# Reordering the opening of a fused graph-attention kernel, and the place of the flag read at its end

## What was changed

The second half of the weights and tiles 1 and 2 of adj are issued only when the first adj tile (and, for the weights, their first half) has landed; x_res is issued after the stack store. On VectorE the steps that make h stand ahead of those that use weights, and the low parts of the folded weights ahead of the ranks. On TensorE h is transposed ahead of the fold, fill_q(0, 0) ahead of the gathers, and 25 warm-up matmuls run in place of 11. ScalarE follows that order. SyncE reads the flag ahead of its wait for the outputs.

```diff
@@ -33,7 +33,7 @@
 SLOTS = TILES * CAP
 RING = 8
 HP = H // 2
-WARM_UP = 11
+WARM_UP = 25
 BLOCKS = TILES // 2
 
 
@@ -811,8 +811,10 @@
                 sp.dma_start(x_rows[:, tiles, :], x_by_tile[:, tiles]).then_inc(x_in[part], 16)
             sp.dma_start(wts[:, 0:WV], weights[:, 0:WV]).then_inc(wts_in, 16)
             sp.dma_start(rows_sb[:, :], bias_rows).then_inc(rows_in, 16)
+
+            sp.wait_ge(wts_in, 16)
+            sp.wait_ge(adj_in[0], 16)
             sp.dma_start(wts[:, WV:W_COLS], weights[:, WV:W_COLS]).then_inc(values_in, 16)
-            sp.dma_start(x_res[:, :, :, :], x_by_half).then_inc(x_res_in, 16)
 
             def step(s):
                 n = block_of(s, PROJECT)
@@ -827,11 +829,12 @@
                 if s == FIRST:
                     sp.wait_ge(stack_copied, 2)
                     sp.dma_start(stack_store, h_stack[:, :].bitcast(F32)).then_inc(stack_stored, 16)
+                    sp.dma_start(x_res[:, :, :, :], x_by_half).then_inc(x_res_in, 16)
             sp.wait_ge(stack_stored, 16)
-            sp.wait_ge(out_done, 16 * 2 * BLOCKS)
             sp.wait_ge(kinds_known, 1)
             with sp.If(sp.value_load(other_kinds[0:1, 0:1]) > 0):
                 dense_sync(sp)
+            sp.wait_ge(out_done, 16 * 2 * BLOCKS)
 
         @block.gpsimd
         def _(pool):
@@ -862,11 +865,13 @@
             nc.gpsimd.affine_select(out=groups[:, :], in_=groups[:, :], compare_op=ALU.is_ge, fill=0.0, base=P - 1,
                                     pattern=[[-GQ, GPT]], channel_multiplier=-1).then_inc(groups_ready, 1)
             nc.gpsimd.memset(w_halves[:, :, :, :], 0.0).then_inc(halves_zero, 1)
-            for t in range(1, 3):
-                load_adj(t)
             nc.gpsimd.tensor_scalar(sel[:, :, :].rearrange("p g (h q) -> p g h q", q=GQ),
                                     ident[:, :].rearrange("p (g q) -> p g q", q=GQ).unsqueeze(2).to_broadcast([P, GPT, H, GQ]),
                                     1.0, 0.0, ALU.mult, ALU.add).then_inc(sel_ready, 1)
+
+            pool.wait_ge(adj_in[0], 16)
+            for t in range(1, 3):
+                load_adj(t)
             pool.wait_ge(halves_zero, 1)
             pool.wait_ge(values_in, 16)
             nc.gpsimd.tensor_tensor(wp_bv[:, :, :], wp, bv_col.unsqueeze(2).to_broadcast([P, HP, D]), ALU.mult).then_inc(bias_products, 1)
@@ -1044,7 +1049,7 @@
 
                 if y == 0 and c == 0:
                     pe.wait_ge(stack_copied, 2)
-                    pe.wait_ge(folded, 3)
+                    pe.wait_ge(folded, 2)
                 bank = q_banks[c] if y == 0 else misc
                 if y >= 1:
                     use("misc", q_full_ready, 2 * q_fill(y, c) + 2)
@@ -1063,7 +1068,7 @@
 
                 if half == 0:
 
-                    pe.wait_ge(folded, 1)
+                    pe.wait_ge(folded, 3)
                 else:
 
                     pe.wait_ge(beta_picked, 1)
@@ -1213,6 +1218,13 @@
 
             pe.wait_ge(warm_ready, 1)
             keep_warm(WARM_UP)
+
+            pe.wait_ge(ident_ready, 1)
+            pe.wait_ge(h_lo, 2)
+            use("misc", stack_copied, 2)
+            for k in range(TILES):
+                last = pe.transpose(misc[:, :].bitcast(F16)[:, P * k:P * k + P], h_nl[:, k, :], ident_16[:, :])
+            last.then_inc(h_turned, 1)
             pe.wait_ge(wts_in, 16)
             fold_scores()
             pe.wait_ge(groups_ready, 1)
@@ -1220,21 +1232,15 @@
             count(0)
             fold_bias()
             rank(0)
-
-            pe.wait_ge(ident_ready, 1)
-            pe.wait_ge(h_lo, 2)
-            use("misc", stack_copied, 2)
-            for k in range(TILES):
-                last = pe.transpose(misc[:, :].bitcast(F16)[:, P * k:P * k + P], h_nl[:, k, :], ident_16[:, :])
-            last.then_inc(h_turned, 1)
-            gather_masks(0)
-            count(1)
+            fill_q(0, 0)
             for f in range(2):
                 gather_keys(0, f)
-            for c in range(HP):
+            gather_masks(0)
+            fill_q(0, 1)
+            count(1)
+            for c in range(2, HP):
                 fill_q(0, c)
-                if c == 0:
-                    rank(1)
+            rank(1)
             fold_constants()
             for f in range(2, 4):
                 gather_keys(0, f)
@@ -1387,17 +1393,19 @@
             for part, tiles in enumerate(halves):
                 act.wait_ge(h_ready, part + 1)
                 nc.scalar.activation(h_nl[:, tiles, 0:D], x_rows[:, tiles, :], ACT.Copy).then_inc(h_hi, 1)
-            high_weights(0)
-            high_weights(1)
             act.wait_ge(h_turned, 1)
             for j in range(2):
                 nc.scalar.activation(h_stack[:, M // 2 * j:M // 2 * j + M // 2],
                                      misc[:, :].bitcast(F16)[:, M // 2 * j:M // 2 * j + M // 2],
                                      ACT.Copy, scale=UNIT).then_inc(stack_copied, 1)
-            copy_masks(0)
+            high_weights(0)
+            high_weights(1)
+            act.wait_ge(folded, 3)
+            high_q(0)
             for f in range(2):
                 copy_keys(0, f)
-            for c in range(HP):
+            copy_masks(0)
+            for c in range(1, HP):
                 high_q(c)
             for f in range(2, 4):
                 copy_keys(0, f)
@@ -1659,50 +1667,50 @@
             dve.wait_ge(sums_ready, 4)
             nc.vector.tensor_scalar(row_var, square_sum, UNIT * UNIT / D, UNIT * UNIT * EPS, ALU.mult, ALU.add).then_inc(var_ready, 1)
 
+            nc.vector.tensor_tensor(both_halves[:, :], ident[:, D:P], ident[:, 0:D], ALU.add)
+            nc.vector.tensor_scalar(bqk[:, :], ident[:, 0:H], 0.0, None, ALU.mult).then_inc(heads_begun, 1)
+            dve.wait_ge(std_ready, 1)
+            nc.vector.reciprocal(row_rstd, row_std).then_inc(rstd_ready, 1)
+            dve.wait_ge(rstd_ready, 1)
+
+            for tiles in halves:
+                nc.vector.scalar_tensor_tensor(x_rows[:, tiles, :], x_rows[:, tiles, :], 0.0,
+                                               row_rstd[:, tiles].unsqueeze(2).to_broadcast([P, MT, D]),
+                                               ALU.max, ALU.mult).then_inc(h_ready, 1)
+            for part, tiles in enumerate(halves):
+                dve.wait_ge(h_hi, part + 1)
+                nc.vector.scalar_tensor_tensor(h_nl[:, tiles, D:P], h_nl[:, tiles, 0:D], -1.0, x_rows[:, tiles, :], ALU.mult, ALU.add)\
+                    .then_inc(h_lo, 1)
             dve.wait_ge(bq_zero, 1)
             dve.wait_ge(wts_in, 16)
             for a, rows in enumerate(both):
                 nc.vector.tensor_copy(bq_two[rows, :, a], bq_col[rows, :]).then_inc(bq_ready, 1)
-            nc.vector.tensor_tensor(both_halves[:, :], ident[:, D:P], ident[:, 0:D], ALU.add)
-            dve.wait_ge(std_ready, 1)
-            nc.vector.reciprocal(row_rstd, row_std).then_inc(rstd_ready, 1)
-            dve.wait_ge(rstd_ready, 1)
-
-            for tiles in halves:
-                nc.vector.scalar_tensor_tensor(x_rows[:, tiles, :], x_rows[:, tiles, :], 0.0,
-                                               row_rstd[:, tiles].unsqueeze(2).to_broadcast([P, MT, D]),
-                                               ALU.max, ALU.mult).then_inc(h_ready, 1)
-            nc.vector.tensor_scalar(bqk[:, :], ident[:, 0:H], 0.0, None, ALU.mult).then_inc(heads_begun, 1)
             dve.wait_ge(heads_begun, 2)
             for a, rows in enumerate(both):
                 nc.vector.scalar_tensor_tensor(bqk[rows, :].rearrange("p (c a) -> p a c", a=2)[:, a], bq_col[rows, :], QSCALE,
                                                bk_col[rows, :], ALU.mult, ALU.mult).then_inc(bias_products, 1)
-            for part, tiles in enumerate(halves):
-                dve.wait_ge(h_hi, part + 1)
-                nc.vector.scalar_tensor_tensor(h_nl[:, tiles, D:P], h_nl[:, tiles, 0:D], -1.0, x_rows[:, tiles, :], ALU.mult, ALU.add)\
-                    .then_inc(h_lo, 1)
+            low_weights(0)
             dve.wait_ge(consts_ready, 6)
             count_used(0)
-            take_ranks(0)
-            for f in range(3):
-                mark(0, f)
+            low_weights(1)
 
             dve.wait_ge(fold_ready, 2)
             nc.vector.tensor_scalar(q_bias[:, :], bias_bank, QSCALE, None, ALU.mult)
             nc.vector.tensor_scalar(q_bias_lo[:, :], bias_bank, QSCALE * UNIT, None, ALU.mult).then_inc(folded, 1)
-            mark(0, 3)
-            for a in range(2):
-                low_weights(a)
+            take_ranks(0)
+            for f in range(4):
+                mark(0, f)
+            low_q(0)
+            low_q(1)
             count_used(1)
+            low_q(2)
             take_ranks(1)
             for f in range(2):
                 mark(1, f)
-            for c in range(HP):
-                low_q(c)
-                if c == 1:
-                    dve.wait_ge(fold_ready, 3)
```

(15 more changed lines are left out.)

## The computation

```python
def layer(atom_embeddings, edges, Wq, bq, Wk, bk, Wv, bv, edge_bias, Wp, bp):
    B, M, D, H, NBT = (128, 128, 64, 8, 5)   # b, m come from the input: 8 graphs, 1024 nodes
    b, m, d = atom_embeddings.shape
    h = edge_bias.shape[1]
    q = (atom_embeddings @ Wq + bq).reshape(b, m, h, d)
    k = (atom_embeddings @ Wk + bk).reshape(b, m, h, d)
    v = (atom_embeddings @ Wv + bv).reshape(b, m, h, d)
    scores = jnp.einsum('bmhd,bnhd->bhmn', q, k) / jnp.sqrt(d)
    scores = scores + jnp.transpose(edge_bias[edges], (0, 3, 1, 2))
    scores = jax.nn.leaky_relu(scores, 0.2)
    scores = jnp.where((edges > 0)[:, None, :, :], scores, -1e9)
    attn = jax.nn.softmax(scores, axis=-1)
    out = jnp.einsum('bhmn,bnhd->bmhd', attn, v).reshape(b, m, h * d)
    return out @ Wp + bp

h = jnp.maximum(_layernorm(x, axis=-1), 0.0)     # x: (8, 1024, 64) f32
x = x + layer(h, adj, ...)                       # adj: (8, 1024, 1024) int32, 0 or 1, one in 128 set
```

## Baseline

| | us |
|---|---|
| time, median of 3 runs (lowest, highest) | 148.49 (148.45, 148.64) |
| the profiled execution: its own time | 148.39 |
| its span on the slowest core (first to last instruction) | 146.6 |
| spans of the 8 cores | 143.0 to 146.6 |
| busy in the span: PE, DVE, ACT, POOL | 125.8, 116.4, 95.9, 86.8 |

### Profiler output for the unedited kernel

The page is one execution under the profiler, slowest core; times in us unless marked ns, Lnnn a source line. Parts: engine busy times, 40 slices in busy tenths (PEclk is TensorE's granted clock), DMA queues, the critical chain, the costliest instruction groups (busy, mean ns, idle before and its releaser), DMA issues.

```text
span 146.6 us, 4092 instructions; the slowest of 8 cores (143.0 to 146.6 us)
## 1 busy us (share of the span) xinstructions
PE 125.8 (86%) x1349; PEld 112.5 (77%) x1349; DVE 116.4 (79%) x476; ACT 95.9 (65%) x266; POOL 86.8 (59%) x157
## 2 busy tenths in 40 slices
PE   7606979995988698999978999999999999999950
PEld 2106859884967687999868989999999999999650
DVE  1706478996999999998999888899989798997510
ACT  3333368995898368978958298889929976425400
POOL 6910101397886989898988977687852734541000
PEclk9999999999999999999999999999999999999995
DMA  5799940035042007200520270000000000000001
GB/s 87 137 176 198 205 164 7 0 44 106 0 89 60 0 0 104 46 0 4 88 55 4 19 129 22 0 0 4 2 8 17 0 2 0 4 5 18 2 12 26
DMA packets 3086, 6.77 MB, mean 46 GB/s; under 512 B 1266, under 2 KB 1522, under 8 KB 3058
## 3 DMA queue, kind: packets, MB, share of 16 engines
q0 software_dynamic: 1152, 4.19, 17.1%
q1 hardware_dynamic: 1906, 2.24, 6.3%
HBM read 9.84 MB, written 0.79 MB: 72 GB/s over the span
## 4 chain that ended last, share of the span: by engine, by line
PE 44%; DVE 25%; DMA 11%; issue 7%; POOL 5%; ACT 3%; SPq 1%; DVEq 0%; POOLq 0%
PE bank L1137 12%; DMA wts<-weights 7%; DVE w L1482 6%; PE bank L1120 6%; DMA adj_bf<-adj_both 4%; DVE onehot L1446 4%; PE bank L1156 4%; DVE w L1511 4%; PE bank L1027 3%; PE bank L1058 2%; PE bank L1092 2%; PE bank L1144 2%; PE bank L1090 2%; PE bank L1093 2%; POOL a_line L880 2%
## 5 line engine op out<-in xcount | busy, mean ns | idle before, releaser
L880 POOL TENSOR_SCALAR a_line<-w,a_bias 128x256 f32<-128x256 f32 x64 | 35.6, 556 | 21.7 <-DVE a_bias L1615 16.7
L1137 PE MATMUL bank<-nat_sb,pt 128*128 128x65 f32 x256 | 34.0, 276 | 2.4 <-DVE o_norm L1504 2.3
L1511 DVE SCALAR_TENSOR_TENSOR w<-w,shift,a_line 128x256 f32<-128x256 f32 x64 | 34.1, 536 | 0.6 <-POOL a_line L880 0.6
L1137 PEld LDWEIGHTS bank<-nat_sb,pt 128*128 128x128 f32 x256 | 31.1, 192 | 2.9 <-issue 2.8
L1482 DVE TENSOR_SCALAR_CACHE_REDUCE w<-bank 128x256 f32<-128x256 f32 x64 | 24.3, 416 | 1.6 <-PE bank L1093 1.5
L1092 PE MATMUL bank<-t_sb,q_hi 128*128 128x256 f32 x64 | 23.2, 365 | 0.0
L1284 ACT ACTIVATE t_sb<-bank 128x512 fp32r<-128x512 f32 x32 | 19.2, 608 | 5.6 <-PE bank L1110 5.5
L1321 ACT ACTIVATE pt<-bank 128x512 f32<-128x512 f32 x32 | 19.1, 598 | 5.3 <-PE bank L1120 5.2
L903 POOL TENSOR_TENSOR q_lo<-q_full,q_hi 128x256 fp32r<-128x256 f32 x24 | 18.7, 781 | 2.0
L1120 PE MATMUL bank<-ident,w 128*128 128x128 f32 x128 | 19.6, 275 | 0.0
L1093 PE MATMUL bank<-t_sb,q_lo 128*128 128x256 f32 x64 | 17.8, 279 | 0.0
(11 more groups left out here) (138 smaller groups left out, 263.0 us busy)
## 6 DMA issues: line engine op xcount, KB each, us to landing
adj_bf<-adj_both POOLq DMA_DIRECT2D x8, 512.0 KB, 6.9
wts<-weights SPq DMA_DIRECT2D x1, 516.0 KB, 10.4
stack_store<-h_stack SPq DMA_DIRECT2D x1, 512.0 KB, 2.6
wts<-weights SPq DMA_DIRECT2D x1, 386.0 KB, 13.8
x_rows<-x_by_tile SPq DMA_DIRECT2D x2, 128.0 KB, 3.1
x_res<-x_by_half SPq DMA_DIRECT2D x1, 256.0 KB, 17.0
out<-out_sb SPq DMA_DIRECT2D x8, 32.0 KB
rows_sb<-bias_rows SPq DMA_DIRECT2D x1, 0.4 KB
```

The source lines that it names most:

```text
L880: nc.gpsimd.tensor_scalar(a_line[:, i % 4, :], w[:, i, :], 5.0, a_bias[:, i:i + 1], ALU.mult, ALU.add)\
L1137: last = pe.matmul(sums_bank(p)[:, u, :], pt[:, p % 2, u, k, :], nat_sb[:, p // PPT % 2, group(p, u), k, :], start=(k == 0), stop=(k == 1))
L1511: nc.vector.scalar_tensor_tensor(w[:, i, :], w[:, i, :], shift[:, i:i + 1], a_line[:, i % 4, :], ALU.add, ALU.max).then_inc(y_ready, 1)
```

## Forecast, written ahead of the run

No engine is full in the opening, which waits for the first half of the weights. 148.5 - 3.6 (2.2 from loads, 1.4 from folds) - 0.9 (flag read) = 144.0 us, between 142.4 and 146.6.

## Timing with the edit

Run time went up by 3.8%.

The changed kernel took 153.68 us (median of 4 runs, 152.9 to 154.96) against 148.47 (4 runs): ratio 1.0377, 95% interval 1.0285 to 1.0469. By the ratio it is slower by about 5.6 us (5.2 us between the two medians), where 4.5 us less were forecast. The profiled execution took 153.3 us, with a span of 151.6 us on core 4.

What follows compares the result with a forecast made beforehand.

Steps and rivals of the forecast that it cites:

- the pipeline behind the folds would be shifted whole: Pipeline after the opening: moves earlier whole with pick_beta, about 3.6 us, as adj tile 3 is loaded by a step.
- this way, at half a microsecond of delay and 149.0 us: Opening: slow warm-ups delay transposes, adj tile 1 lands late, pipeline starts half a microsecond later; 149.0 us; slower given 0.06.
- the faster one as won for the whole opening: TensorE in the opening: with 25 warm-ups reaching to about 9 us, the folds run at the 2.4 GHz level.
- The weights were to land 2.2 us earlier: Opening loads: x, first weights and adj tile 0 are in at about 10.0 us instead of 12.2.
- h itself was ready as forecast: VectorE and ScalarE in the opening: h is split and ready to be transposed near 10 us.
- The rates of before, 87, 137 and 176 GB/s: Opening loads: the page's rates, at which the first 1.28 MB are in at about 10.0 us.
- The folds were to be 1.4 us shorter: TensorE's folds in the opening: 2.88 us before, 1.4 us less at the faster clock level.
- The flag read was worth about 0.9 us: End of the kernel: the flag read overlaps the outputs' flight, worth about 0.9 us by estimate.

## Afterwards

### Why the prediction was wrong

The forecast was 144.0 us and the kernel took 153.68 against 148.47 before, slower by 5.6 us by the ratio of 1.0377. Two causes make up that loss: a tile of adj that lands late, and a slower clock of TensorE behind the gaps in which it stands idle.

- **The main cause is adj tile 1, which now lands late.** The step that failed is that the pipeline behind the folds would be shifted whole. The forecast took the move of the loads as a gain for the weights and never set the new landing of tile 1 against the new time at which its keys are counted. On the slowest core the tile was issued at 11.84 us instead of 5.62 and was in at 23.07, after 3.73 us of waiting; before, its count ran at 19.81 us without a wait. With all loads put back the ratio fell from 1.0377 to 1.0137, 3.6 us of the 5.6. Putting back the issue of adj tiles 1 and 2 alone gave the same within the noise, 1.0106. The forecast had named this way, at half a microsecond of delay and 149.0 us, and priced it too low. It left out what the trace shows: a held-back load starts on empty engines (DMA share 0.00 up to 14.5 us, 2.9 us after the first of these issues) and then shares them with the second weights, the stack store, x_res and tile 2 (share 0.98 to 1.04 from 15 to 23 us).
- **With the old order the same loads cost less.** Put into the kernel before they gave a ratio of 1.0103, 1.5 us. TensorE waited for the tile there on all eight cores, but it came at 18.6 to 19.5 us. The times alone do not settle this, as 3.6 and 1.5 us differ by less than the uncertainty of 2.5 us; the landing times do show it. With the old order the stack store is issued at 15.0 us or later, and in the changed kernel at 11.0 to 13.2 us, just behind the tile. That this store is what holds the tile back was not tried.
- **The second is the clock behind the gaps.** The forecast saw the 1.2 and 2.4 GHz levels and took the faster one as won for the whole opening. The new order lets TensorE idle, at the count of tile 1 for its landing and around the ranking of that tile for VectorE. After that the granted clock was 0.50 from 24 to 34 us on the slowest core, where the old order had matmuls at the faster level from 24.1 us. On two other cores it was at 0.50 from 11 and 14 us on, before the wait, and stayed there past 30 us. With all loads put back six of the eight cores still had such a slow stretch behind the ranking, one of them after gaps of 0.95 and 0.74 us; from the count to the first scores of the pipeline it was 9.4 to 11.1 us on these six and 8.0 on the other two. With eight spare matmuls in those gaps no core had one before 34 us, and it was 7.8 to 8.7 us on all. In time, spare matmuls in the gap around the ranking, with the old loads, took the ratio from 1.0137 to 0.9988 (2.2 us). Spare matmuls there and ahead of the count, in the full change, took it from 1.0377 to 1.0237 (2.1 us). Each of these two differences is hardly larger than its uncertainty of 1.9 and 1.8 us; they agree with each other. So as measured the clock costs the same with either set of loads, and the loads cost the same without the spare matmuls (3.6 us) as with them (3.7 us).
- **The weights were to land 2.2 us earlier.** They came 0.8 us earlier on the slowest core, at 11.4 us; h itself was ready as forecast, and its transposes began at 9.72 us. The rates of before, 87, 137 and 176 GB/s, were not kept: the three slices after moved 80, 138 and 129. And it was the slowest core alone that was read: in the execution before, five of the eight cores had started their fold of the weights by 9.2 us. In the changed order the fold stands behind the transposes, at 9.4 to 10.4 us on six cores, later than on any of those five.
- **The folds were to be 1.4 us shorter.** On six of the eight cores this came nearly as forecast: they took 1.60 to 1.66 us, where 2.88 was the usual time before. On the slowest core they took 2.38 us, only 0.5 us less: the clock fell to 0.53 in the stretch from 12 to 13 us, within the fold. With 11 warm-ups in place of 25 the folds took 2.89 us on all cores and the changed kernel 153.51 us, so the shorter folds had no effect that the time shows.
- **The flag read was worth about 0.9 us.** From the last output issue to the end of the span it is 2.9 us on the mean of the cores and was 3.7, so 0.7 us (from the unrounded means): this step held. It was read from traces and not run alone, but the kernel with the old order and the new loads, which reads the flag late, has between 3.5 and 3.6 us, and the changed kernel with all loads put back, which reads it early, 2.9.

The fall of the clock agrees with the Trainium skill, TensorE: Matmul & The Clock Gate, section "HAM oscillation — how this bites in real kernels", which describes a kernel that waits for a DMA between bursts of matmuls and starts each burst at the slow clock. The trace agrees, with 0.50 granted behind the wait of 3.73 us. The next section there, "A second HAM failure mode: psum-queue depth-cycling", tells of a clock that goes up and down when TensorE often idles for a moment between groups of matmuls. The gaps of 0.95 and 0.74 us around the ranking resemble that, but here they are two single waits for VectorE and no cycling through banks.

The Trainium skill, DMA: Bandwidth & Descriptors, section "Anatomy of one DMA — SWDGE (gpsimd) path", gives about 2.0 us as the fixed cost of one DMA and puts most of it behind the last byte. The slowest core here differs: 2.7 us passed between the issue of the tile, at 11.84 us, and the first traffic, at about 14.5 us. On the two cores that issued it first, at 10.8 to 10.9 us, it was less than 1 us. The measurement decides, and it says that the time before the first byte varied from core to core.

With the old loads and the gap filled the time is the same as before (0.9988, 0.9940 to 1.0035), though in the two profiled executions the first scores come 0.7 us earlier on the mean of the cores and the end 0.7 us sooner after the outputs. In those two executions the gain is there in full: the mean span is 143.6 us for 145.0. But the profiled execution of the kernel before was one with late weights on three of its cores (11.2 to 12.7 us); over all executions of that comparison the mean spans are 143.8 and 144.2 us. So most of the lead in that pair of traces comes from a slow execution of the kernel before, which is luck.

What stays open: why of the 0.7 us of the flag read only about 0.35 us is left in the mean spans over all executions, why the DMA engines start two to three microseconds after the issue on some cores and less than one on others, and whether the early stack store is what holds tile 1 back beyond 19.5 us.

### What to carry to other kernels

Before a load is held back to clear the way for another, write down when its first reader will want it. Count with idle DMA engines at the start (here less than one to three microseconds, by core) and with everything else that is released at the same moment. When work is reordered on a half-idle engine, look for the new gaps on TensorE and price the slower matmuls behind each gap as well as the gap. Where the metric is the slowest of 8 cores, read the landing times on all of them: in one execution of the kernel before, the fold of the weights started at 7.8 us on one core and at 12.7 us on another.

### What was unexpected of the hardware

- In one execution a gap of about 1 us was followed by a lower clock on one core and not on another: in the new order with all loads put back, core 0 (one gap, 0.94 us) kept 0.91 to 1.00, and core 1 (gaps of 0.95 and 0.74 us) went to 0.50. The spans of these two cores were 141.9 and 149.2 us; 1.9 us of that difference was there already at the fold, which waited for the weights on core 1 (10.66 and 12.52 us).
- On that core 1 the clock stayed at 0.50 from 24 to 28 us and at 0.53 from 28 to 34 us, although TensorE was busy for all of 4.00 and 6.00 us.
- The granted clock of the profile was 1.00 on the slowest core before for the whole opening, though its q matmuls started 0.21 us apart until 24 us and 0.12 us apart after. The distance of matmul starts is the surer sign of the level.
